# A recurrent chain with a long convolution: six token groups become seven, with every running sum in PSUM

## What was changed

Group (2, 4), 256 tokens, becomes two of 128, (2, 3) and (3, 4). All running sums now lie in PSUM: before, the second half of the 256-token group did not fit its 248 columns of the bank and kept its sum in SBUF. ACT and POOL take 13 taps of each of the first five groups and 11 of the sixth (before 13, 13, 11, 11, 11), so the groups (4, 5) and (5, 6) have 38 DVE operations in place of 42; the last group stays. The placement lets a tap in when half of its estimated cost is free in place of all of it, and counts more of DVE's other work: more for `hid_lo`, 165 ns for each gate step, 100 ns where the recurrence's outputs are added.

```diff
@@ -170,14 +170,14 @@
 X3_AT = [OUTPUT_AT[UNITS * c + UNITS - 1] for c in range(CHUNKS)]
 
 
-GROUPS = [(0, 2), (2, 4), (4, 5), (5, 6), (6, 7), (7, 9)]
+GROUPS = [(0, 2), (2, 3), (3, 4), (4, 5), (5, 6), (6, 7), (7, 9)]
 LAST_GROUP = len(GROUPS) - 1
 TAP_OPS = KD * TAPS
 
 FOLDED = 22
 
 
-SUMMED_TAPS, SUMMED_EVERY = [13, 13, 11, 11, 11, 4], [2, 1, 1, 1, 1, 1]
+SUMMED_TAPS = [13, 13, 13, 13, 13, 11, 4]
 
 EARLY_TAPS = TAPS - CHUNK_TOKENS[-1] // B
 FIRST_SUMMED = [TAPS - n for n in SUMMED_TAPS[:-1]] + [EARLY_TAPS - SUMMED_TAPS[-1]]
@@ -218,28 +218,32 @@
     return order
 
 
+def other_work(g):
+
+    tokens = lambda n: CHUNK_TOKENS[n // UNITS]
+    wide = [n for n in units_at(W1_AT, g - 2) + units_at(HIDDEN_AT, g - 2) if n % UNITS < SHARED_UNITS]
+    work = sum(70 + 2 * tokens(n) * 25 // 24 for n in wide) + sum(150 + 2 * tokens(n) * 25 // 24 for n in units_at(LOW_AT, g))
+    work += 335 * (g in X3_AT) + 100 * (g < T and (g + 1) % SPIKE_STEPS >= SPIKE_STEPS - 2)
+    return work + 165 * sum(len(gate_steps_at(c, g - at - 1)) for c, at in enumerate(CHUNK_AT))
+
+
 def tap_slots():
-
 
     slots, g, room = [], 0, 0
     for q, (a, b) in enumerate(GROUPS):
         cost = 130 + sum(CHUNK_TOKENS[a:b]) * 25 // 24
         slots.append([])
         for _ in range(GROUP_TAPS[q] if q < LAST_GROUP else OWN_EARLY):
-            while room < cost or g <= X3_AT[b - 1 if q < LAST_GROUP else b - 2]:
+            while room < cost // 2 or g <= X3_AT[b - 1 if q < LAST_GROUP else b - 2]:
                 g += 1
                 late = sum(336 if n < UNITS * (CHUNKS - 1) else 187 for _, n, _ in moe_at(g)) or 600
-                wide = [n for n in units_at(W1_AT, g - 2) + units_at(HIDDEN_AT, g - 2) if n % UNITS < SHARED_UNITS] + units_at(LOW_AT, g)
-                busy = sum(69 + 2 * CHUNK_TOKENS[n // UNITS] * 25 // 24 for n in wide)
-                busy += 335 * (g in X3_AT) + 170 * any(2 <= g - at - 1 <= GATE_OPS // 2 + 1 for at in CHUNK_AT)
-                room = min(room, cost) + (SLOT_ROOM if g < CHAIN_SLOTS else LATE_ROOM * late) - busy
+                room = min(room, cost // 2) + (SLOT_ROOM if g < CHAIN_SLOTS else LATE_ROOM * late) - other_work(g)
             room -= cost
             slots[q].append(g)
     return slots
 
 
-
-SLOT_ROOM, LATE_ROOM, ACT_ROOM = 700, 1.0, 700
+SLOT_ROOM, LATE_ROOM, ACT_ROOM = 700, 1.0, 780
 TAP_SLOTS = tap_slots()
 TAPS_END = [t[-1] for t in TAP_SLOTS]
 
@@ -260,7 +264,7 @@
 for _q, _n in enumerate(SUMMED_TAPS):
     _at = max(X3_AT[GROUPS[_q][1] - (1 if _q < LAST_GROUP else 2)] + 2, SUMMED_AT[-1][-1] + 2 if SUMMED_AT else 0)
     _cost = 186 + sum(CHUNK_TOKENS[GROUPS[_q][0]:GROUPS[_q][1]]) * 5 // 6
-    SUMMED_AT.append(free_slots(_at, CHAIN_SLOTS, _cost, SUMMED_EVERY[_q], KD * _n))
+    SUMMED_AT.append(free_slots(_at, CHAIN_SLOTS, _cost, 1, KD * _n))
 MERGE_AT = [max(TAPS_END[q], SUMMED_AT[q][-1] + 3) + 1 for q in range(LAST_GROUP)]
 
 PROJECT_AT = [at + 3 for at in MERGE_AT]
@@ -384,7 +388,7 @@
         ps_logits, ps_cond = spike_bank[:, spike_cols:spike_cols + N_ROUTED], y_bank[:, 0:N_ROUTED]
         ps_post = [view(b, 2 * P) for b in hid_bank]
         u_mem = view(dve_bank, B)
-        conv_sums = [dve_bank[:, KD * B:KD * B + 2 * P], dve_bank[:, KD * B + 2 * P:]]
+        conv_sums = [dve_bank[:, KD * B + kd * 3 * P // 2:KD * B + (kd + 1) * 3 * P // 2] for kd in range(KD)]
 
         ps_last = view(hid_bank[0], 2 * P)
         out_banks = [view(b, P) for b in (*rnn_bank, spike_bank, y_bank, *hid_bank[1:], dve_bank)]
@@ -953,7 +957,7 @@
 
                 k, kd = OWN_TAPS[q][i // KD], i % KD
                 n, done = group_size(q), sum(GROUP_TAPS[:q])
-                total = conv_sums[kd][:, 0:n] if n <= conv_sums[kd].shape[1] else conv[q % 2][:, kd, 0:n]
+                total = conv_sums[kd][:, 0:n]
                 out = total if i < GROUP_TAPS[q] - KD else conv[q % 2][:, kd, 0:n]
                 at = group(q).start + k * B
                 window = stream[:, kd, at:at + n]
```

## What the kernel has to compute

```python
x = x + rnn(x)        # h = tanh(x_t @ Wx.T + h @ Wh.T), 256 steps in order
x = x + spiking(x)    # u = a*(u-s) + (1-a)*(x_t @ W.T + s @ Vz); s = u > 1
x = x + moe(x)        # 2 shared experts (silu), 8 routed ones (gelu), top 2 gates
x = x + state(x)      # below

def state(x):         # the kernel of the convolution is cond, K = 32 taps
    conv = conv_b + sum(x_pad[:, k:k+L, :] * conv_w[k, 0] for k in range(32))
    proj = conv @ Wp + bp
    b_t, c_t, u = softplus(proj[..., :64]), tanh(proj[..., 64:]), x @ Ws + bs
    # s = decay * s + dt * b_t * u_t ; y = c_t * s, over the 256 steps
    return y @ Wo + bo
```

## Where the time went without the edit

| | us |
|---|---|
| median of 3 runs | 391.57 |
| lowest, highest | 388.25, 397.03 |
| the profiled execution: its time | 390.02 |
| its span on the slowest core (the others 382.7 to 386.5) | 387.9 |
| PE busy in the span | 351.3 (91%) |
| DVE busy | 306.0 (79%) |
| ACT busy | 212.9 (55%) |
| POOL busy | 216.7 (56%) |
| chain that ended last, by engine | PE 69%, DVE 20%, issue 6%, ACT 3%, DMA 2% |

### Profiler output for the unedited kernel

One profiled execution on the slowest core, in us unless ns is written; L12 is line 12 of the kernel. 1 busy time (PEld: TensorE's weight loads), 2 busy tenths in 40 slices (PEclk: granted clock), 3 DMA queues, 4 the chain that ended last, 5 costly groups with the idle time before them and its releaser, 6 DMA issues.

```text
span 387.9 us, 22308 instructions; the slowest of 8 cores (382.7 to 387.9 us)
## 1 busy us (share of the span) xinstructions
PE 351.3 (91%) x8918; PEld 335.4 (86%) x8918; DVE 306.0 (79%) x1778; ACT 212.9 (55%) x993; POOL 216.7 (56%) x408
## 2 busy tenths in 40 slices
PE   0689988999899999999999888899999997979896
PEld 0577877899899999999999888899899996979795
DVE  2588698568456899975667899999788989998874
ACT  4456556435565356456553754555655564776815
POOL 0677547612542176338733686568545764896740
PEclk9999999999999999999999999999999999998899
DMA  7996402002100100010002000020002000110003
GB/s 185 306 299 173 113 4 32 3 5 33 30 4 3 59 4 4 6 59 4 4 3 60 3 3 5 3 59 3 3 5 59 6 3 4 56 31 3 3 2 108
DMA packets 6870, 16.99 MB, mean 44 GB/s; under 512 B 1776, under 2 KB 3056, under 8 KB 6768
## 3 DMA queue, kind: packets, MB, share of 16 engines
q1 hardware_dynamic: 6544, 15.30, 14.4%
q10 hardware_dynamic: 224, 0.27, 0.2%
HBM read 14.49 MB, written 1.08 MB: 40 GB/s over the span
## 4 chain that ended last, share of the span: by engine, by line
PE 69%; DVE 20%; issue 6%; ACT 3%; DMA 2%; SPq 0%; DVEq 0%; ACTq 0%
PE rnn_bank L530 21%; PE hid_bank L530 19%; PE spike_bank L530 14%; PE y_bank L530 13%; DVE hid_lo L1071 4%; DVE dve_bank L975 3%; PE hid_bank L643 2%; DVE dve_bank L1009 2%; DMA stream<-x_t 2%; DVE w_split L1042 1%; DVE h_split L1018 1%; DVE minus_kept L1023 1%; DVE spikes L1012 1%; DVE conv L975 1%; DVE act_g L1051 1%
## 5 line engine op out<-in xcount | busy, mean ns | idle before, releaser
L530 PE MATMUL rnn_bank<-h_split,wh_split 128*128 128x40 f16 (+3 forms) x3060 | 132.4, 182 | 16.1 <-DVE h_split L1018 10.4
L530 PEld LDWEIGHTS rnn_bank<-h_split,wh_split 128*128 128x128 f16 x3060 | 110.6, 98 | 25.9 <-DVE h_split L1018 14.6
L530 PE MATMUL hid_bank<-stream_split,w_split 128*128 128x128 f16 (+1 forms) x1728 | 119.4, 214 | 2.4 <-DVE act_g L1051 2.4
L776 ACT ACTIVATE h_split<-rnn_bank 128x8 f16<-128x8 f32 x255 | 45.1, 177 | 137.8 <-PE rnn_bank L530 136.1
L530 PEld LDWEIGHTS hid_bank<-stream_split,w_split 128*128 128x128 f16 x1728 | 92.5, 98 | 2.6 <-DVE act_g L1051 2.5
L530 PE MATMUL spike_bank<-spikes,v_split 128*128 128x40 f16 (+3 forms) x2040 | 92.0, 180 | 3.0 <-DVE spikes L1012 1.5
L530 PE MATMUL y_bank<-hid_hi,w_split 128*128 128x128 f16 (+1 forms) x864 | 91.0, 214 | 1.7 <-DVE hid_lo L1071 0.8
L1009 DVE TENSOR_TENSOR dve_bank<-spike_bank,minus_kept 128x8 f32<-128x8 f32 x256 | 43.6, 170 | 55.1 <-PE spike_bank L530 52.3
L1187 POOL TENSOR_TENSOR hid<-hid,gates_all 128x256 f32<-128x256 f32 (+1 forms) x72 | 59.1, 823 | 40.7 <-ACT hid L806 26.3
L1198 POOL TENSOR_TENSOR tap_sum<-tap_sum,tap_product 128x128 f32<-128x128 f32 (+2 forms) x114 | 65.2, 583 | 26.6 <-ACT tap_product L829 26.4
L530 PE MATMUL y_bank<-hid_lo,w_split 128*128 128x128 f16 (+1 forms) x432 | 74.9, 214 | 0.0
(11 more groups left out here) (144 smaller groups left out, 440.0 us busy)
## 6 DMA issues: line engine op xcount, KB each, us to landing
rows<-big_w SPq DMA_DIRECT2D x14, 512.0 KB, 8.7
gates_all<-gates_scratch SPq DMA_DIRECT2D x7, 512.0 KB, 4.0
stream<-x_t SPq DMA_DIRECT2D x1, 896.0 KB, 16.7
small<-small_w SPq DMA_DIRECT2D x1, 772.0 KB, 8.6
small<-small_w SPq DMA_DIRECT2D x1, 571.0 KB, 13.6
gates_all<-gates_scratch SPq DMA_DIRECT2D x2, 256.0 KB, 4.4
out_t<-stream SPq DMA_DIRECT2D x2, 256.0 KB, 2.6
out_t<-stream SPq DMA_DIRECT2D x1, 320.0 KB, 2.7
```

Of the source, the lines that this page charges most:

```text
L530: last = nc.tensor.matmul(out, w, v, start=first and j == 0, stop=j == len(pairs) - 1, skip_group_check=True)
L776: nc.scalar.activation(h_split[0][:, :, step(g + 1)], at, ACT.Tanh, scale=1.0 / W_SCALE).then_inc(h_hi_done, 1)
```

## Expected

PE bounds most of the span, DVE the stretch of the 256-token group. Of 7 to 8 us delay there, 6 are recovered and about 1 lost again, 5 to 6 net: 385.5 us, range 379 to 391.5.

## On the chip

The kernel now needs 0.65% more time.

| | before | changed |
|---|---|---|
| median of 20 runs each, us | 389.87 | 391.92 |
| ratio, 95% interval | | 1.0065 (1.0044 to 1.0085) |
| span of the profiled execution, slowest core, us | 387.9 | 389.2 |

What follows compares the result with a forecast made beforehand.

Steps and rivals of the forecast that it cites:

- The middle: Recurrence steps, 200 to 280 us: DVE's taps of the 256-token group delay them; the split recovers 5 to 6 us net.
- the last stage: DVE nearly full, 18.3 of 20 us from 340 to 360; spread-out taps counted as nothing, give or take 2 us.
- The strongest way to the other side: Taps of group (6, 7) end after the last expert outputs, fold and tail start later, nothing won mid-kernel: 395 us.
- The price of the SBUF form: Taps of the 256-token group: 712 ns in SBUF against 477 for the same width in PSUM; the change removes it.

## Review

### Why the prediction was wrong

The prediction was 385.5 us (379 to 391.5), a gain of 5 to 6 us on 391.57, the median of three runs; over 20 runs the kernel before took 389.87 us. Measured were 391.92 us, a loss of 2.05 us (ratio 1.0065).

**The middle was right.** The prediction said that DVE's taps of the 256-token group hold up the recurrence, and that the split recovers 5 to 6 us net. In the changed kernel the routing logits of the last chunk, which mark the end of the recurrences, come at 327.2 us instead of 332.8 (medians of the eight cores), 5.6 us earlier; PE's idle time on the recurrence from 200 to 280 us fell from 6.5 to 0.6 us, and DVE's busy time rose by 1.1 us (306.0 to 307.1), where 1 to 2 were forecast. That the 5.6 us meet the forecast so closely is in part luck: these are single executions, and the cores of one differ by 3 to 5 us. With DVE's taps placed by the old rule and all else as changed the gain was 3.3 us, and 5.1 us with the products of ACT and POOL early besides, which points to the split and the other shares of the work more than to the new estimate. No run separates the narrower groups from the sums in PSUM.

**The step that failed is the last stage, counted as nothing, give or take 2 us.** There the kernel lost 8.4 us: 1.8 us between the logits of the last chunk and the last x3, the sum that adds the last expert outputs to the stream (30.8 to 32.6 us; the cause stays open: with the products of ACT and POOL early it was 30.4 us, but 32.0 with DVE's taps put back as well), and 6.6 us between the last x3 and the first copy of the last group's results (10.8 to 17.4 us). 5.6 less 8.4 us is the loss of 2.8 us in these medians, and 2.05 us in the times.

**The main cause of the outcome is the late projection of group (6, 7).** It waits for the merge of what DVE, ACT and POOL have summed for this group. Before, it ran 5.7 us ahead (359.73 against 365.44 us on the slowest core) of the last x3, and the fold, PE's 44 passes for the last group's last taps, started as soon as that x3 was out. In the changed kernel the merge of this group moved from slot 298 to 311, behind the last x3 in slot 307, and its results were copied out 4.9 us behind that x3 instead of 3.3 us ahead of it. The fold waits for these copies, and so does a chain of a table load, two activations, a sum and a product on POOL, the scan and the last taps; the last projection waits for both. In all four kernels with the late projection the last group's first copy came 12.2 to 12.7 us behind these copies, in the two with the early one 10.8 us behind the last x3. So in the changed kernel the copies set the end: 364.7 + 12.5 = 377.2 us. Moving this merge late in the old kernel, with nothing else changed, brought the last group's first copy 2.8 us later and made the kernel 9 us slower (397.6 against 388.6 us, ratio 1.0224); about 4 of these were lost in the output behind it, at a lower clock (11.7 us instead of 7.5). Moving both the taps of DVE and the products of ACT and POOL early in the changed kernel made it 4.1 us faster than the old one (385.1 against 389.2 us, ratio 0.9881).

**The strongest way to the other side was half of it.** As the strongest case against itself the prediction named the taps of group (6, 7) ending behind the last expert outputs, but only DVE's, and tied it to no gain in the middle; its 395 us did not come. Two parts each end too late for a projection ahead of the last x3 in slot 307: DVE's taps in slot 306 (before 297), and the products of ACT and POOL in slot 307 (before 292). With DVE's taps put back alone the kernel took 393.6 us, with the products early alone 393.6 us as well; only both together gave the gain. The prediction looked at DVE's load and left out that ACT's queue grows: by a seventh group with 26 products, and by the four products more that each of two later groups hands over from DVE. At 35 or 36 slots for 26 products, and 32 slots to a chunk, the products of group (6, 7) start in slot 286 instead of 271.

**The price of the SBUF form came with POOL's work.** The prediction took 712 ns against 477 as the price of a tap of 256 tokens whose sum lies in SBUF instead of PSUM. In the trace of the kernel before, these 18 SBUF taps vary from 0.47 to 1.12 us, most of them with what POOL does at the time. DVE's timeline, then POOL's:

```profile
214.75 1.03 DVE L975 SCALAR_TENSOR_TENSOR conv<-stream,small,conv 128x256 f32<-128x256 f32 x1
...
217.69 1.12 DVE L975 SCALAR_TENSOR_TENSOR conv<-stream,small,conv 128x256 f32<-128x256 f32 x1
...
226.21 0.47 DVE L975 SCALAR_TENSOR_TENSOR conv<-stream,small,conv 128x256 f32<-128x256 f32 x1
```

```profile
214.64 0.86 POOL L1187 TENSOR_TENSOR hid<-hid,gates_all 128x256 f32<-128x256 f32 x1 [0.73 <-ACT hid L806]
...
217.68 0.85 POOL L1187 TENSOR_TENSOR hid<-hid,gates_all 128x256 f32<-128x256 f32 x1 [1.42 <-ACT hid L806]
...
226.81 0.73 POOL L1198 TENSOR_TENSOR tap_sum<-tap_sum,tap_product 128x256 f32<-128x256 f32 x1 [0.59 <-ACT tap_product L829]
```

The two long taps start just after an operation of POOL and end behind it; the short one, in a gap of POOL, costs what the PSUM form costs. A tap of the same width with its sum in PSUM took 0.48 us beside POOL too (from 221.38 us, within POOL's two additions of 220.45 to 222.05 us). The Trainium skill, page "SBUF — State Buffer", section "Who interferes with whom", says that a DVE instruction with two inputs in SBUF and a GpSimd instruction that reads SBUF exclude each other for their whole length; these rows agree with it. What this price cost the whole kernel no run here shows.

### What to carry to other kernels

When work is spread out or cut into more pieces, follow each piece to the end of the program: who consumes the last one, and what else hangs on it. Here the work of three engines on one group met in one merge, so the latest of them decided, and mending either of two late ones alone did not shorten the time; such parts are tried together. A wait just ahead of a closing stage on PE can cost more than its length: here 1.8 us of idle time were followed by an output of 13.5 us at half the clock, where other cores took 7.4.

### What the runs showed of the hardware

A faster fold could be followed by a slower output. In the changed kernel with only the products of ACT and POOL early, two cores whose fold ran at full clock (7.4 us) idled 1.8 us between the passes behind it and the last projection, and their output ran at a granted clock of 0.50, the lower of the two levels (1.2 of 2.4 GHz): spans of 390.6 and 391.3 us. The other six had a slower fold (9.2 to 10.3 us), no such gap, and spans of 384.5 to 387.2 us. In the old kernel with the late merge the core with the slowest fold (9.1 us) again had the shortest span, 385.3 us, and one with a fold of 7.4 us, and again 1.8 us idle behind it, had 392.8 us. On the slowest core of the changed kernel PE was idle ahead of the fold instead: from 360 to 370 us it was busy for 6.73 us at a mean clock of 0.57, the projection of group (6, 7) took 2.28 us instead of 1.12 and the fold 10.15 us instead of 9.10, and the output then ran at full clock. The Trainium skill, page "TensorE: Matmul & The Clock Gate", section "The HAM clock gate", says that the throttled state is the default and that activity releases it; these windows agree in that the lower level came behind idle stretches and the full one behind a busy fold.
